# Moving the last part of a tables pass into the first hop of a graph kernel, and another end of the hops

### What is the reference?

```python
h = relu(layernorm(x))
x = x + hgcn_conv(hgcn_conv(proj(expmap0(h)), W1, b1), W2, b2)    # hops 1 and 2
h = relu(layernorm(x))
m = (edge_attr_2[:, :, None] * h[src][:, None, :]).reshape(E, 256) @ W.T + b
x = x + segment_sum(m, dst)                                       # hop 3

def hgcn_conv(x, src, dst, w, W, b):
    h = hyp_linear(x, W, b)            # tanh and artanh factors of each row, times x @ W.T, plus a bias
    msg = w[:, None] * logmap0(h)[src]
    h = proj(expmap0(segment_sum(msg, dst)))
    return proj(expmap0(relu(logmap0(h))))
```

### What was edited?

Four things. The part of the tables pass that makes `rel` and `slot_row` becomes `finish_tables`, a generator that DVE works off during the first steps of hop 1, six links in each step; its buffers live in `Early`. POOL gathers the first two quads of hop 1 in the tables pass. The last two groups of hops 1 and 2 (4 and 3 quads) become one of 7. The messages of the last 21 quads of each (p from `LATE` = 77 on) are scaled by ACT, four activations a quad, and no longer by one DVE operation a quad.

```diff
 def tables_pass(nc, c, io, dram, early):
 ...
+                pool.wait_ge(src_out, 1)
+                for q in range(early.QUADS):
+                    pool.sem_inc(may_gather, 1)
+                    for t in range(4):
+                        at = 4 * q + t
+                        g.indirect_dma_start(out=early.raw[:, at * D:(at + 1) * D], out_offset=None, in_=io["x"],
+                                             in_offset=bass.IndirectOffsetOnAxis(ap=c.src_col[:, at:at + 1].bitcast(U32), axis=0)
+                                             ).then_inc(early.landed[q], 16)
+                pool.wait_ge(gathered, 16 * PAIRS * BLK)
 ...
-                dve.wait_ge(gathered, 16 * PAIRS * BLK)
-                for j in range(2):
-                    v.tensor_tensor(needed[:, j], needed[:, j], over(node0[:, 0, :], P), ALU.subtract)
 ...
-                dve.wait_ge(rel_ps, 1)
 ...
-                dve.wait_ge(slots_in, 16)
-                row = c.slot_row
 ...
 def fused_hop(nc, c, name, sem, sb, ctx, sum_ps, sums, layer, normed, source, x=None, x2=None, early=None):
 ...
-    plan = Plan([3, 4] + [7] * 12 + [4, 3])
+    plan = Plan([3, 4] + [7] * 13)
     PARTS = 3
+    LATE = plan.begin[-PARTS]
+    QUADS = early.QUADS if early is not None else 0
 ...
     def fast_pool(pool):
-        for q in range(NQ):
+        for q in range(QUADS, NQ):
 ...
         def multiply_again(p):
             pe.wait_ge(taken, p + 1)
-            at_least(pe, scaled, p - 1)
+            at_least(pe, scaled, min(p - 1, LATE))
+            at_least(pe, late_scaled, p - 1 - LATE)
 ...
         for step in range(plan.steps):
+            if early is not None and step == 2:
+                banks = (sum_ps[0], sum_ps[1], again_ps[0])
+                pe.wait_ge(rel_ready, 1)
+                for j in range(PAIRS):
+                    for b in range(BLK):
+                        last = pe.transpose(banks[j][:, b * P:(b + 1) * P], early.needed[:, j, b, :], c.ident[:, :])
+                last.then_inc(rel_ps, 1)
+            if early is not None and step == plan.back[0]:
+                pe.wait_ge(listed, 1)
 ...
+        def scale_late(p):
+            par, k = place(p)
+            act.wait_ge(multiplied_again, p + 1)
+            act.wait_ge(late_factors, plan.group[p] - plan.group[LATE] + 1)
+            at_least(act, added, p - RING + AHEAD + 1)
+            for r in range(4):
+                last = act.activation(ring_quad(p)[:, r * D:(r + 1) * D], again_ps[p % 2][:, r * D:(r + 1) * D], ACT.Copy,
+                                      scale=facs[par][:, k + r:k + r + 1])
+            last.then_inc(late_scaled, 1)
 ...
             if normed and step < NQ:
                 lift(step)
+            for p in plan.at(plan.back, step - 1):
+                if p >= LATE:
+                    scale_late(p)
             for n in plan.at(plan.evict, step):
 ...
+        def finish_tables():
 ...
+            yield from link(v.tensor_tensor(early.needed[:, 2], early.needed[:, 2], over(early.before0[:, :], P), ALU.subtract))
+            dve.sem_inc(rel_ready, 1)
 ...
+            dve.wait_ge(rel_ps, 1)
 ...
+            dve.sem_inc(listed, 1)
 ...
         def add_bias(p, r):
             par, k = place(p)
-            dve.wait_ge(scaled, p + 1)
+            if p < LATE:
+                dve.wait_ge(scaled, p + 1)
+            else:
+                dve.wait_ge(late_scaled, p - LATE + 1)
 ...
+        if early is not None:
+            begin_chain("tables", finish_tables(), None, None)
 ...
             for p in back:
-                scale(p)
+                if p < LATE:
+                    scale(p)
                 meanwhile()
 ...
+            advance("tables", 6, step)
```

More of the change, by code:

```diff
@@ L65, in semaphores @@
 @contextmanager
-def semaphores(nc, prefix):
-    handed = []
+def semaphores(nc, prefix, also=()):
+    handed = list(also)
     def sem(name):
@@ L155, in __init__, with tables_pass @@
         self.b_l1 = sb("b_l1", [P, D], F32)
-def tables_pass(nc, c, io, dram):
+class Early:
+    QUADS, RAWS = 2, 8
+    def __init__(self, nc, sb):
+        self.raw = sb("early_raw", [P, self.RAWS * 4 * D], F32)
+        self.needed = sb("early_needed", [P, PAIRS, BLK, P], F32)
+        self.node0 = sb("early_node0", [P, BLK], F32)
+        self.before0 = sb("early_before0", [P, BLK], F32)
+        self.pick = sb("early_pick", [P, WILD, COLS // 4, 4], F32)
+        self.slots = sb("early_slots", [1, COLS * 4], F32)
+        self.columns = sb("early_columns", [1, 4], F32)
+        self.landed = [nc.alloc_semaphore(name=f"early_landed{i}") for i in range(self.QUADS)]
+def tables_pass(nc, c, io, dram, early):
     with semaphores(nc, "tb") as sem, ExitStack() as ctx:
@@ L190, in tables_pass @@
         crowd = sb("crowd", [P, COLS // 4])
[L191 to L198, removed]
+        pick, needed, slots, columns = early.pick, early.needed, early.slots, early.columns
         bad = sb("bad", [P, 4])
@@ L201, in tables_pass @@
             sb(n, [P, BLK]) for n in ("next0", "span", "lead", "live", "wide", "far", "near"))
-        needed = sb("needed", [P, PAIRS, BLK, P])
-        slots = sb("slots", [1, COLS * 4])
-        any_third = sb("any_third", [1, COLS // 4])
         slow = sb("slow", [1, 1])
@@ L227, in tables_pass @@
         cols_ps = sem("cols_ps")
-        cols_out = sem("cols_out")
+        src_out = sem("src_out")
+        may_gather = sem("may_gather_early")
         w_ps = sem("w_ps")
-        rel_ready = sem("rel_ready")
-        rel_ps = sem("rel_ps")
         b_norm_ready = sem("b_norm_ready")
@@ L324, in _ @@
                 last.then_inc(flags_ps, 1)
[L325 to L330, removed]
                 pe.wait_ge(b_col_ready, 1)
@@ L382, in _ @@
                 v.tensor_scalar(packed[:, :, 0:PAIRS], lap[:, :, :].rearrange("p j b -> p b j"), float(D), None, ALU.mult)
-                v.tensor_scalar(before0[:, :], node0[:, 0, :], -1.0, None, ALU.add)
+                v.tensor_copy(early.node0[:, :], node0[:, 0, :])
+                v.tensor_scalar(early.before0[:, :], node0[:, 0, :], -1.0, None, ALU.add)
                 link(v.tensor_scalar(packed[:, :, PAIRS], span[:, :], float(PAIRS - 1), None, ALU.is_ge))
@@ L420, in _ @@
                 dve.wait_ge(cols_ps, 1)
[L421 to L424, removed]
+                link(v.tensor_copy(c.src_col[:, :], bank[1][:, :]))
+                dve.sem_inc(src_out, 1)
+                for n, to in enumerate((c.weight_col, c.attr_col[0], c.attr_col[1], c.dst_col)):
+                    v.tensor_copy(to[:, :], bank[2 + n][:, :])
                 dve.wait_ge(w_ps, 1)
@@ L428, in _ @@
                 v.tensor_copy(c.w_l1[:, :], bank[6][:, 2 * P:4 * P])
-                dve.wait_ge(gathered, 16 * PAIRS * BLK)
-                for j in range(2):
-                    v.tensor_tensor(needed[:, j], needed[:, j], over(node0[:, 0, :], P), ALU.subtract)
-                link(v.tensor_tensor(needed[:, 2], needed[:, 2], over(before0[:, :], P), ALU.subtract))
-                dve.sem_inc(rel_ready, 1)
                 link(v.tensor_tensor(b_norm[:, :], b_clamp[:, :], b_inv[:, :], ALU.mult))
@@ L1328, in at, with fused_hop @@
         return [q for q, s in enumerate(steps) if s == step]
-def fused_hop(nc, c, name, sem, sb, ctx, sum_ps, sums, layer, normed, source, x=None, x2=None):
+def fused_hop(nc, c, name, sem, sb, ctx, sum_ps, sums, layer, normed, source, x=None, x2=None, early=None):
     def ps(n, shape):
         return ctx.enter_context(nc.psum_tensor(f"{name}_{n}", shape, F32))
-    plan = Plan([3, 4] + [7] * 12 + [4, 3])
+    plan = Plan([3, 4] + [7] * 13)
     PARTS = 3
@@ L1343, in fused_hop @@
     nroots = 3 if normed else 2
+    LATE = plan.begin[-PARTS]
     BY_DVE = 0 if normed else 2
     ends_here = x2 is not None
+    QUADS = early.QUADS if early is not None else 0
+    assert early is None or early.RAWS == RAWS
     HELD = plan.held if ends_here else STAGES
-    raw = sb("raw", [P, RAWS * 4 * D])
+    raw = sb("raw", [P, RAWS * 4 * D]) if early is None else early.raw
+    if early is not None:
+        third = sb("third", [P, WILD, COLS // 4, 4])
+        third_rel = sb("third_rel", [P, WILD, COLS // 4])
+        third_row = sb("third_row", [1, 2 * WILD, COLS // 4, 4])
+        third_slot = sb("third_slot", [1, 2 * WILD, COLS // 4])
+        unused = sb("unused", [1, WILD, COLS // 4])
+        any_third = sb("any_third", [1, COLS // 4])
+        rel_ready, rel_ps, listed = sem("rel_ready"), sem("rel_ps"), sem("listed")
     turned = [sb(f"turned{i}", [P, 4 * P]) for i in range(TURNS)]
@@ L1394, in fused_hop @@
     scaled = sem("scaled")
+    late_factors, late_scaled = sem("late_factors"), sem("late_scaled")
     messages = sem("messages")
@@ L1425, in wait_landed @@
     def wait_landed(eng, q):
-        eng.wait_ge(landed[q % RAWS], 64 * (q // RAWS) + 16 * tiles_in(q))
+        if q < QUADS:
+            eng.wait_ge(early.landed[q], 64)
+        else:
```

(51 more changed lines are left out.)

### What does the profiler show before the change?

The page is one execution under the profiler, slowest core; times in us unless marked ns, Lnnn a source line. Parts: engine busy times, 40 slices in busy tenths (PEclk is TensorE's granted clock), DMA queues, the critical chain, the costliest instruction groups (busy, mean ns, idle before and its releaser), DMA issues. The chain is left out here.

```text
span 1920.8 us, 40593 instructions
## 1 busy us (share of the span) xinstructions
PE 1414.4 (74%) x10014; PEld 1285.4 (67%) x10014; DVE 1623.1 (84%) x6240; ACT 1308.0 (68%) x6322; POOL 1133.3 (59%) x1204
## 2 busy tenths in 40 slices
PE   1156788888887746688887888856057898888887
PEld 1146688878887736678777777755046877777776
DVE  5456799999998816589999999999358999999998
ACT  0179899999995126789999989956145555555551
POOL 3277777777760047777777766000377777777750
PEclk8569899999999957789999999979579999999999
DMA  2023243334331222233555545324515665656654
GB/s 56 20 54 81 70 108 104 107 106 109 103 98 56 61 71 54 53 87 109 150 142 146 146 134 144 89 78 132 152 52 131 162 158 158 159 157 163 158 146 130
DMA packets 302423, 210.99 MB, mean 110 GB/s; under 512 B 29448, under 2 KB 283207, under 8 KB 302167
## 3 DMA queue, kind: packets, MB, share of 16 engines
q1 hardware_dynamic: 264248, 130.25, 24.1%
q0 software_dynamic: 37920, 77.74, 16.2%
HBM read 130.62 MB, written 77.25 MB: 108 GB/s over the span
## 5 line engine op out<-in xcount | busy, mean ns | idle before, releaser
L1964 POOL DMA_INDIRECT ec_raw<-x,src_col x391 | 369.7, 946 | 294.8 <-issue 293.0
L1438 POOL DMA_INDIRECT eb_raw<-sums,src_col x391 | 377.0, 964 | 251.0 <-issue 231.4
L1438 POOL DMA_INDIRECT ea_raw<-in_x,src_col x391 | 370.3, 947 | 150.8 <-issue 142.6
L1489 PE MATMUL eb_sum_ps<-eb_ring,eb_select 128*128 x1568 | 224.8, 296 | 56.1 <-issue 29.1
L2003 PE MATMUL ec_sum_ps<-ec_ring,ec_select 128*128 x1568 | 218.5, 289 | 49.6 <-DVE ec_stage L2153 39.8
L2003 PEld LDWEIGHTS ec_sum_ps<-ec_ring,ec_select 128*128 128x128 f32 x1568 | 194.9, 195 | 88.0 <-issue 81.7
L1489 PEld LDWEIGHTS eb_sum_ps<-eb_ring,eb_select 128*128 128x128 f32 x1568 | 204.3, 206 | 71.6 <-issue 67.9
L1489 PE MATMUL ea_sum_ps<-ea_ring,ea_select 128*128 x1568 | 209.1, 286 | 19.0 <-DVE ea_select L1777 10.2
L1489 PEld LDWEIGHTS ea_sum_ps<-ea_ring,ea_select 128*128 128x128 f32 x1568 | 195.1, 200 | 24.8 <-issue 23.6
L1465 PE MATMUL ea_prod_ps<-w_t,ea_turned 128*128 128x129 f32 x784 | 122.6, 304 | 94.2 <-ACT ea_turned L1525 83.1
L2037 ACT ACTIVATE ec_turned<-ec_turn_ps 128x512 f32<-128x512 f32 x98 | 58.6, 598 | 193.9 <-PE ec_turn_ps L1980 189.9
(11 more groups left out here) (316 smaller groups left out, 4003.1 us busy)
## 6 DMA issues: line engine op xcount, KB each, us to landing
sums<-ea_stage SPq DMA_DIRECT2D x98, 256.0 KB
x<-eb_stage SPq DMA_DIRECT2D x98, 256.0 KB
ec_stage<-x SPq DMA_DIRECT2D x196, 128.0 KB
eb_x_in<-in_x SPq DMA_DIRECT2D x97, 256.0 KB
out<-ec_stage SPq DMA_DIRECT2D x97, 256.0 KB
ea_raw<-in_x,src_col POOLq DMA_INDIRECT x391
eb_raw<-sums,src_col POOLq DMA_INDIRECT x391
ec_raw<-x,src_col POOLq DMA_INDIRECT x391, 3.0
```

The source lines that it names most:

```text
L1438: nc.gpsimd.indirect_dma_start(out=raw[:, at * D:(at + 1) * D], out_offset=None, in_=source, in_offset=bass.IndirectOffsetOnAxis(ap=c.src_ ...
L1489: return pe.matmul(sum_ps[n % 2][:, r * D:(r + 1) * D], select[n % 2][:, 2 * r + j, :], ring[:, bass.ds(where, D)], **flags)
L1964: nc.gpsimd.indirect_dma_start(out=raw[:, at * D:(at + 1) * D], out_offset=None, in_=x2, in_offset=bass.IndirectOffsetOnAxis(ap=c.src_col[ ...
```

### What were the times without the change?

| what | value |
|---|---|
| time, median of 3 | 1923.38 us (1921.15 to 1924.75) |
| the profiled execution: its time, its span | 1922.52 us, 1920.8 us |
| busy of the span | PE 1414.4 (74%), DVE 1623.1 (84%), ACT 1308.0 (68%), POOL 1133.3 (59%) |
| DVE in 40 slices (tenths) | 5456799999998816589999999999358999999998 |
| ACT in 40 slices | 0179899999995126789999989956145555555551 |
| gathers of hop 1 (L1438, x391) | 370.3 us busy, 150.8 us idle before them, 142.6 of it "issue" |
| busy in 1200 to 1210 us (end of hop 2's gathers) | PE 9.09, DVE 10.00, ACT 10.00, POOL 0.00 us |
| busy in 1260 to 1270 us (end of hop 2) | PE 6.74, DVE 9.76, ACT 7.18, POOL 0.00 us |

### What happened to the run time?

Faster: a run takes 1.7% less time than it did.

| | before | after |
|---|---|---|
| median of 4 | 1923.89 us (1921.15 to 1924.75) | 1890.35 us (1887.48 to 1892.03) |
| the profiled execution's span | 1920.8 us | 1885.8 us |
| busy PE, DVE | 1414.4, 1623.1 us | 1408.1, 1581.5 us |
| busy ACT, POOL | 1308.0, 1133.3 us | 1343.1, 1134.1 us |

The ratio is 0.9826, with a 95% interval of 0.9809 to 0.9843: faster by 33.5 us.

A forecast was written before the change was run, and what follows sets the result against it. DVE was taken to bind the way in and, with ACT full before and PE nearly as full, the hop ends; -19, -5 and -3 us sum to -27, so 1923 becomes 1896 us, range 1880 to 1911.

The forecast's parts named there:

- The way in: Start of hop 1: barrier some 12 us earlier, first compute about 19 us earlier, table work mostly absorbed; -19 us.
- The end of hop 1: Last steps of hop 1: +6 us in steps 93 to 98, -11 us after step 98; net -5 us.
- the -11: Hop 1 after step 98: one chain less saves 7 to 8 us of DVE work, 14 scalings 9.5; PE limits.
- the +6: Hop 1, steps 93 to 98: ACT gets about 1.3 us a quad, DVE loses 0.68; about +1 us a step.
- The end of hop 2: Last steps of hop 2: +7 us in full steps, some -10 for chains and scalings after them; net -3 us.
- The rival to the forecast: Both hop ends: ACT binds, late quads add about 45 us; about 1938 us; slower by over 0.2% given 0.04.

### Why was the prediction right in its sum, and where a term was not?

The prediction was 1896 us in a range of 1880 to 1911, against 1923 before; 1890.35 us was measured. **The main cause is work taken off two places: the table work off the way into hop 1, with two quads gathered ahead (19.4 us when this is changed alone, ratio 0.9899), and one chain of small DVE operations off the end of each of hops 1 and 2 (17.9 us when only the last groups of 4 and 3 quads become one of 7, ratio 0.9907).** Together, without the scaling by ACT, they give 1882.76 us; the scaling gives a part back, in hop 1: with it left out there alone the ratio is 0.9789 for 0.9826.

**The way in: right.** The step was that the barrier comes 12 us earlier and the first compute 19 us, and that the table work vanishes in steps where DVE waits for gathers. The first gather of the hop came 11.4 us earlier and the first turned quad 17.8; with this part alone hop 2 began 19.1 us earlier, so the 17 us of table work cost nothing.

**The end of hop 1: the net was right partly by luck, as the -11 was made up wrongly.** The step was -11 us after the last gathered quads, for one chain less and for scalings moved off DVE, limited by PE, and +6 for ACT's extra work where it is full. The net was -5 us, and hop 1 became 4.6 us shorter. But the chain alone brought 12.5 us (hop 1 590.3 to 577.8 us with the groups merged and nothing else changed), where 7 to 8 had been counted, and the scaling by ACT cost 6 to 8 us (585.7 us with it, 577.7 and 579.4 us in two runs without). With ACT scaling only the last 14 quads hop 1 took 579.1 us, so 6.6 us of the cost come with the 7 quads in ACT's full steps, 0.9 us a step in ACT's timeline; the +6 was right. The scalings of the 14 others, 9.5 us of DVE work, were to bring the rest of the -11 and brought nothing; that the chain alone brought more than was counted made up for it.

What the prediction had wrong there is the path. It let DVE bind the end and took PE, at a granted clock of 0.83, as a limit that stays. With only the groups merged the end of hop 1, from its last turned quad to its last eviction, went from 87.8 to 75.0 us: DVE had 9.3 us less to do, and PE, with the same 448 matmuls, was busy for 58.4 us for 65.5, at a clock of 1.00 for 0.89. With the scaling moved to ACT as well, DVE had another 8.9 us less and the stretch was 3.5 us longer than with the scaling on DVE: PE was busy for 64.0 us for 61.1, at 0.90 for 0.96, and DVE's bias step waited 21.2 us for ACT. Once the chain is gone the stretch follows PE, whoever scales: the six runs with 58.2, 58.4, 60.4, 61.1, 61.7 and 64.0 us of PE busy took 75.4, 75.0, 78.7, 78.0, 79.9 and 81.5 us. Why the clock was lowest in the whole change is not shown.

**The end of hop 2: this term was mis-sized, and it is the main reason why the time was under 1896 us.** The step was -3 us, +7 in full steps and -10 after them; by the profiles hop 2 became 12.8 us shorter, 4.1 more up to the last turned quad and 17.0 less after it. Merging the groups brought 9.1 us after it in the run with nothing else changed and 11.5 us in the one with the new way in, and the scaling by ACT on top another 5.5 us there. DVE is busy for 109.9 of the last 122.9 us of hop 2 before, so an operation less there is nearly time less: 10.5 us of DVE work gone made 9.1 us with the clock at 0.81 for 0.80, and 10.7 us made 11.5 with the clock at 0.84. The prediction counted some 10 us for the chains and the scalings together, and the chains alone bring that.

A chain costs nearly the same whatever its width: in the end of hop 1 most of its operations take 0.17 us on 16 columns before and 0.17 to 0.18 us on 28 after, and the widest, on 84 columns, 0.24 us where those on 48 took 0.21 us. That is why one group of 7 is cheaper than one of 4 and one of 3. The Trainium skill, VectorE: DVE Perf Modes, in the section "The TRN2 errata — SBUF-src ops pay a fixed extra latency per instruction", states a measured fixed term of about 150 cycles beside a term that grows with the elements, which at its 0.96 GHz is an estimate of 0.156 us for the fixed part; the trace agrees with its 0.17 us on few columns.

Four activations of 128 columns with a pointer as scale took 1.12 to 1.14 us in most steps, 0.28 us apiece, for one DVE operation of 0.69 us on all 512. The Trainium skill, ScalarE: Activation LUTs, section "What ACT_TABLE_LOAD costs", gives 280 ns plus 0.833 ns an element for an activation with one pointer operand, less 93 ns of overlap back to back: an estimate of 0.294 us apiece, and the trace agrees to 5%.

**The other side.** The rival to the forecast was that ACT binds both ends, so that most late quads put their 1.3 us on the path and the time rises to about 1938 us. Part of its mechanism is real, in hop 1's full steps, but it is 6.6 us and not 45: after hop 1's last gathered quad ACT is idle for 48 of 81.5 us, even with the scaling.

What stays open: how much of the chain's gain in the end of hop 1 is the clock (PE's busy time is 4.5 us less of 9.8 in one run, 7.1 of 12.8 in another); how much the two early quads bring (2.4 us by the profile at the end of hop 1, 8.5 us by the ratio); and whether the scaling by ACT helps in hop 2 at all, as its 2 us are within the 2 to 4 us that the length of hop 2 scatters between runs of the same code.

### What carries over to other kernels?

Where one engine is full and its operations are small, count operations, not elements: merging two short groups of a serial chain removes a whole chain, and here 10.5 us of DVE work in the end of hop 2 made 9.1 us of time. Move work to an idle engine only where the receiving engine is idle in those very steps, and ask first which engine ends the stretch: here DVE was relieved of 8.9 us in the end of hop 1, PE was not, and the stretch was 3.5 us longer. When two stretches with the same matmuls differ in length, compare PE's busy time and clock before giving the difference to another engine. Set-up work of a pipeline can be done inside its first steps, if the engine that does it waits there anyway.

### What did the runs show of the hardware that was not expected?

The granted clock of TensorE rose when DVE had less to do. In the end of hop 1 PE does the same 448 matmul records in every kernel. Before, it did them over 87.8 us, with 10.2 us of waits for DVE's selection matrices, the longest 3.8 us, at a mean clock of 0.89; with the groups merged, over 75.0 us, with 4.6 us of such waits, the longest 1.4 us, at 1.00 (2.4 GHz throughout), and PE was busy for 58.4 us for 65.5. The kernel with only the way in changed stayed at 0.89. In the two other runs with merged groups and the scaling on DVE it was 0.96 and 1.00, and in the whole change 0.90. So a part of the gain from the missing chain came through the clock: in hop 1 more came off (12.8 us) than DVE's work (9.3 us).
